# Router and experts' first product in three passes of rounded halves

### What does this kernel compute?

```python
# 8 batches of 128 tokens, D = 256; 8 experts of 16 inner units
x = x + xattn(layernorm(x), ctx, Wq, Wk, Wv, Wo, q_norm_w, k_norm_w, pos, pos2)
xn = layernorm(x)
logits = einsum('bth,eh->bte', xn, router_w)        # 8 columns
weights = softmax(logits)
top_w, top_idx = top_k(weights, 2)
gate = weights * sum(one_hot(top_idx, 8), axis=-2)
h = einsum('bth,eih->beti', xn, down_w)             # 128 columns
out = einsum('beth,bte->bth', einsum('beti,ehi->beth', silu(h), up_w), gate)
x = x + out
```

### What does the change do?

```diff
--- before.py
+++ after.py
@@ -152,6 +152,10 @@
         aT_lo = sb("aT_lo", [P, REP, P], F32R)
 
         x2T = sb("x2T", [P, DT, P])
+        x2T_hi = sb("x2T_hi", [P, DT, P], F32R)
+        x2T_lo = sb("x2T_lo", [P, DT, P], F32R)
+        ffn_hi = sb("ffn_hi", [P, DT, NE + EI], F32R)
+        ffn_lo = sb("ffn_lo", [P, DT, NE + EI], F32R)
         xT_whole = x2T
         lmax = sb("lmax", [P, 1])
         lexp = sb("lexp", [P, NE])
@@ -228,6 +232,8 @@
         s_wo = sem("projected")
         s_x2 = sem("residual_added")
         s_x2Tps, s_x2T = sem("x2T_in_psum"), sem("x2T_made")
+        s_x2lo = sem("x2T_lo_made")
+        s_fhi, s_flo = sem("ffn_hi_made"), sem("ffn_lo_made")
         s_h, s_lmax, s_lbias, s_lact = (sem(n) for n in ("h_in_psum", "logit_max", "logit_bias", "ffn_activated"))
         s_silu, s_gate, s_f = sem("ffn_silu"), sem("ffn_gated"), sem("ffn_gate_steps")
         s_agTps, s_agT = sem("agT_in_psum"), sem("agT_made")
@@ -503,6 +509,14 @@
                     scale_probs(g)
                     q_scale(g + 1)
                     return
+                if n == 5:
+                    pool.wait_ge(s_fhi, 1)
+                    g_.tensor_tensor(ffn_lo[:, :, :], ffn_in_w[:, :, :], ffn_hi[:, :, :].bitcast(F32),
+                                     ALU.subtract).then_inc(s_flo, 1)
+                if s == 2 and 1 <= b < B:
+                    pool.wait_ge(s_x2T, g - s)
+                    g_.tensor_tensor(x2T_lo[:, :, :], x2T[:, :, :], x2T_hi[:, :, :].bitcast(F32),
+                                     ALU.subtract).then_inc(s_x2lo, KV)
                 if n + 1 < GROUPS:
                     q_add(g + 1)
                 if n < GROUPS - 1:
@@ -694,7 +708,8 @@
                     experts_act(g - s)
                 if s == 2 and 1 <= b <= B:
                     act.wait_ge(s_x2Tps, g - s)
-                    copy(x2T[:, :, :].rearrange("p t n -> p (t n)"), ps_tr[:, 0:D]).then_inc(s_x2T, KV)
+                    copy(x2T[:, :, :].rearrange("p t n -> p (t n)"), ps_tr[:, 0:D])
+                    copy(x2T_hi[:, :, :].rearrange("p t n -> p (t n)"), ps_tr[:, 0:D]).then_inc(s_x2T, KV)
                 for h in range(REP):
                     if n < GROUPS:
                         if h % 2 == 0:
@@ -736,6 +751,9 @@
                 if n in w_late:
                     for c in w_late[n]:
                         split_w(c)
+                if n == 4:
+                    act.wait_ge(s_small, 32)
+                    copy(ffn_hi[:, :, :], ffn_in_w[:, :, :]).then_inc(s_fhi, 1)
                 if s == 3 and b + 2 < B:
                     act.wait_ge(s_kvps, g - s + KV + 3)
                     act.wait_ge(s_ctx, (g - s + 2 * KV) * 4)
@@ -1595,11 +1613,11 @@
                     else:
                         pe.wait_ge(s_silu, g - s - KV)
                     if b == 1:
-                        pe.wait_ge(s_small, 32)
-                    pe.wait_ge(s_x2T, g - s)
+                        pe.wait_ge(s_flo, 1)
+                    pe.wait_ge(s_x2lo, g - s)
                     for t in range(DT):
-                        ins = t_.matmul(ps_kv[:, 0:NE + EI], x2T[:, t, :], ffn_in_w[:, t, :],
-                                        start=t == 0, stop=t == DT - 1)
+                        ins = three(ps_kv[:, 0:NE + EI], x2T_hi[:, t, :], x2T_lo[:, t, :],
+                                    ffn_hi[:, t, :], ffn_lo[:, t, :], t == 0, t == DT - 1)
                     ins.then_inc(s_h, KV)
 
             run_slots(pe, slot)
```

### Where does the old version spend its time?

How to read it: one execution, slowest core, us unless ns; L and a number is a source line. 1 busy time by engine, 2 the same in 40 slices (tenths; PEclk the granted TensorE clock), 3 DMA queues, 4 the chain that set the end, 5 groups by cost and what they waited for, 6 DMA issues and landing times.

```text
span 319.6 us, 6659 instructions
## 1 busy us (share of the span) xinstructions
PE 308.8 (97%) x1920; PEld 263.5 (82%) x1920; DVE 282.9 (89%) x623; ACT 242.0 (76%) x877; POOL 226.1 (71%) x351
## 2 busy tenths in 40 slices
PE   7997999999999999999999999999999999999984
PEld 7474778888888888889888888889888898887773
DVE  4799998999989998899889998899889998889874
ACT  3798898768787777678886777688876777787841
POOL 5899969888878788487784788577794885464301
PEclk9999999999999999999999999999999999999998
DMA  7902221201000100001000100001000010001001
GB/s 251 327 4 68 101 82 68 67 16 35 1 2 17 47 5 1 0 19 51 0 1 4 32 33 0 0 16 49 0 0 0 2 31 2 0 3 34 2 0 33
DMA packets 7225, 11.23 MB, mean 35 GB/s; under 512 B 928, under 2 KB 5536, under 8 KB 7200
## 3 DMA queue, kind: packets, MB, share of 16 engines
q1 hardware_dynamic: 6480, 9.55, 9.0%
q0 software_dynamic: 288, 1.05, 1.0%
q10 hardware_dynamic: 432, 0.33, 0.3%
HBM read 9.88 MB, written 1.05 MB: 34 GB/s over the span
## 4 chain that ended last, share of the span: by engine, by line
PE 78%; DVE 10%; issue 4%; ACT 3%; POOL 3%; DMA 1%; DVEq 0%; SPq 0%; POOLq 0%; ACTq 0%
PE ps_tr L1262 9%; PE ps_pT L1262 7%; PE ps_o L1257 5%; PE ps_s L1257 4%; PE ps_s L1259 4%; PE ps_o L1259 4%; PE ps_o L1258 4%; PE ps_s L1258 4%; PE ps_q L1257 4%; PE ps_kv L1257 4%; PE ps_kv L1259 4%; PE ps_kv L1258 4%; PE ps_q L1259 4%; PE ps_q L1258 4%; PE ps_pT L1258 4%
## 5 line engine op out<-in xcount | busy, mean ns | idle before, releaser
L702 ACT ACTIVATE probs<-ps_s,sbias,qscale 128x256 f32<-128x256 f32 x116 | 64.2, 561 | 35.1 <-DVE sbias L974 35.0
L832 DVE TENSOR_TENSOR pT_lo<-ps_pT,pT_hi 128x512 fp32r<-128x512 f32 x64 | 43.5, 683 | 5.8 <-ACT pT_hi L567 5.7
L567 ACT ACTIVATE pT_hi<-ps_pT 128x512 fp32r<-128x512 f32 x64 | 38.0, 598 | 7.7 <-PE ps_pT L1262 7.5
L264 POOL TENSOR_TENSOR qrot<-qprod 128x256 f32<-128x256 f32 x31 | 22.9, 738 | 29.3 <-DVE qprod L866 28.9
L1262 PE MATMUL ps_pT<-ident,probs 128*128 128x128 f32 x256 | 38.3, 273 | 1.2 <-DVE probs L1003 0.5
L1257 PE MATMUL ps_s<-kT_lo,qT_hi 128*128 128x256 f32 x128 | 38.7, 302 | 0.1
L866 DVE TENSOR_TENSOR qprod<-ps_q,q_tab 128x1024 f32<-128x1024 f32 x31 | 37.8, 1221 | 0.9 <-PE ps_q L1282 0.2
L472 POOL TENSOR_TENSOR probs<-probs,rsums_pool 128x512 f32<-128x512 f32 x31 | 32.8, 1059 | 8.1 <-DVE rsums_pool L1214 8.1
L967 DVE TENSOR_REDUCE ps_o<-ps_s 128x2 f32<-128x512 f32 x58 | 37.4, 688 | 0.5 <-PE ps_s L1259 0.4
L1262 PEld LDWEIGHTS ps_pT<-ident,probs 128*128 128x128 f32 x256 | 30.6, 140 | 8.1 <-issue 1.3
L1259 PE MATMUL ps_s<-kT_hi,qT_hi 128*128 128x256 f32 x128 | 36.0, 281 | 0.0
(11 more groups left out here) (246 smaller groups left out, 993.1 us busy)
## 6 DMA issues: line engine op xcount, KB each, us to landing
w_raw<-in_weights SPq DMA_DIRECT2D x9, 512.0 KB, 3.5
x_ln<-in_x SPq DMA_DIRECT2D x8, 128.0 KB, 2.3
w_hi<-in_weights POOLq DMA_DIRECT2D x2, 512.0 KB, 6.1
x_res<-in_x SPq DMA_DIRECT2D x8, 128.0 KB, 2.0
out<-later_tokens SPq DMA_DIRECT2D x7, 128.0 KB, 1.9
ctx_raw<-in_ctxT SPq DMA_DIRECT2D x6, 128.0 KB, 2.1
w_raw<-in_weights SPq DMA_DIRECT2D x2, 256.0 KB, 3.9
ffn_in_w<-in_experts_in SPq DMA_DIRECT2D x1, 136.0 KB, 5.4
```

The source lines that it names most:

```text
L567: return a_.activation(dst, src, ACT.Copy)
L702: ins = a_.activation(probs[:, h, :], ps_s[h // 2][:, (h % 2) * KEYS:(h % 2 + 1) * KEYS], ACT.Exp, bias=sbias[:, h:h + 1], scale=qscale[:, ...
L832: return v_.tensor_tensor(dst, src, hi.bitcast(F32), ALU.subtract)
```

### How long did it take before?

| | |
|---|---|
| median of three runs | 321.48 us |
| the profiled execution's own time | 321.31 us |
| its span in the trace | 319.6 us |
| TensorE busy | 308.8 us, 97% of the span |
| VectorE busy | 282.9 us, 89% |
| ScalarE busy | 242.0 us, 76% |
| GpSimd busy | 226.1 us, 71% |
| chain that ended last | TensorE 78%, VectorE 10%, issue 4% |

### What was predicted before the run?

TensorE was taken to bound the steady part; six passes at 0.66 us a batch against 0.47 lose 0.19 us, 1.1 us over six batches, with other engines' work mostly hidden, above 321.31 us: 322.4 us, range 320.7 to 325.5.

### Did it help?

About level: a run takes 0.36% more time than it did.

| | before | after |
|---|---|---|
| median | 321.74 us (10 runs) | 322.66 us (10 runs) |
| ratio, 95% interval | | 1.0036 [1.0019, 1.0052] |
| the profiled execution's own time | 321.31 us | 322.35 us |
| its span | 319.6 us | 320.6 us |
| TensorE busy | 308.8 us | 309.4 us |

The kernel became slower by 0.36% by the ratio, about 1.16 us; the two medians differ by 0.92 us.

What follows compares the result with a forecast made beforehand.

Steps and rivals of the forecast that it cites:

- TensorE sets the pace: Steady part, 121 to 157 us: TensorE is busy 35.99 of 36.00 us, so what the change adds there is paid.
- The price of a narrow pass: Product into ps_kv: weight loads hold each 136-column pass to about 0.11 us, 0.66 us a batch, 1.1 us lost over six.
- a lower rate for narrow passes: Rival at ps_kv: 0.235 us a pass, 5.6 us over six batches, about 327 us; no chance of its own given.
- The other engines: ScalarE's 0.39 us copy hides in a 0.75 us wait; GpSimd's 0.74 us subtraction meets 0.64 us, 0.1 us delay mostly hidden.
- The term that was mis-sized: Splitting the weights, done once: perhaps 0.4 and 0.8 us on engines with room.

Runs made afterwards that it cites:

- the halves only: The changed kernel with its six rounded passes put back to the whole 32-bit product, copies, subtraction and weight split kept; 321.95 us beside 321.66 us, ratio 1.0012.

### Why was the prediction right, and which term it left out?

**The outcome and its cause.** The change made the kernel 0.36% slower (ratio 1.0036 [1.0019, 1.0052]): 322.66 us, where 322.4 us, a loss within half a per cent, was forecast. That forecast is 1.1 us above the 321.31 us of the profiled execution, and the measured loss is 0.92 us by the medians and 1.16 us by the ratio. The main cause is the time that TensorE's six rounded passes take in place of the product's four full-precision records, 0.19 us a batch in six batches, 1.14 us. It is shown twice, by the distance in the trace from the product of the first batch to that of the sixth. With all of the change but the passes it was 181.94 us (181.90 before), and the time had a ratio of 1.0012 [0.9995, 1.0029] to before. With the passes and none of the added work per batch on ScalarE and GpSimd, the distance was 182.86 us, against 182.85 us in the change. The agreement of the totals is closer than the sum earns: it left out a wait of 0.21 us that comes once, and the times of whole executions also hold what TensorE's clock does at the very end, which differs between executions and is told under the things I had not expected.

**TensorE sets the pace.** This was read from its 35.99 busy us in a window of 36.00 before the change. It held: in the changed kernel the window shows 36.00 of 36.00, and the loop became longer by the time that was added to TensorE.

**The price of a narrow pass.** The forecast argued that by its columns a pass of 136 columns would take 0.063 us, but that each brings a weight load and would be held at about 0.11 us. The six passes stepped by 0.11 us. The forecast had no row for that figure: it named steps of 0.12 us and none under it, and with 0.12 us a pass the same sum gives 6 x 0.12 - 0.47 = 0.25 us a batch, 1.5 us in all. A piece of the chain before the change has the figure, four transposes of 128 columns in 0.44 us, though it doesn't say which of their two operands holds them there:

```profile
158.17 0.44 PE ps_pT L1262 x4
```

That a rounded pass is held by its load, and not by a lower rate for narrow passes, was open, since both fit 136 columns. With 64 moving columns in place of 136 the step stayed at 0.11 us; with 64 stationary columns in place of 128 it fell to 0.065 us. So the stationary side set the step. That it is the load of the operand, and not the partitions written, which were halved with it, is argued and not shown. 136 columns at the rate of a 256-column pass (0.117 us) are an estimated 0.062 us, so with 64 stationary columns the moving columns may have become the limit; no run varied them there. The Trainium skill, page "TensorE: Matmul & The Clock Gate", section "LDWEIGHTS (loading the stationary operand)", puts a load at its columns divided by 1.2, in ns, which is an estimated 107 ns for 128 columns and 53 ns for 64. The trace agrees at 128, where the passes step by 0.11 us; at 64 the step of 0.065 us allows a load of 53 ns, but doesn't measure it. The same section says that the columns of the stationary operand count and not its rows; no run here varied the rows.

**Why three passes lost to a product that counts as four.** The full-precision product left two records for each half of the inner dimension of 256, four a batch, each stepping 0.12 us: the whole took 0.47 us. The rounded form needs three passes for each half, six a batch, of 0.11 us. In the other rounded products of this kernel, with 256 or 512 moving columns, a pass takes 0.12 or 0.23 us, longer than the 0.11 us to which the stationary operand holds a narrow one; at 136 columns the 0.11 us are paid, six times.

**The other engines.** The forecast had the second copy on ScalarE (0.39 us) hidden in a wait of 0.75 us, and the subtraction on GpSimd (0.74 us) nearly hidden in a wait of 0.64 us. Both held: the exponential's wait shrank to 0.54 us, the low half of the tokens was ready over 4 us ahead of the product, and with both of them but without the passes the loop lost 0.04 us over five batches.

**The term that was mis-sized.** The split of the weights into halves, done once, was said to fall on engines with room and was put at nothing. GpSimd had no room just there: the low half of the weights (0.78 us) stands ahead of the rotated queries, and TensorE waited 0.21 us for these, once. When one more subtraction of 0.74 us was put behind it, that wait grew to 0.9 us; moved to the end of the slot, both together made TensorE wait 0.95 us in the next slot. GpSimd's share of 71% over the span had hidden that around slot 5 it runs close to the chain. The term is small, 0.07% of the time.

**Against the sum of the spans.** The profiled spans differ by 1.0 us (319.6 and 320.6): the first projection began 0.62 us earlier in the changed kernel's execution (6.76 against 7.38 us, when its data came), from there to the first product it lost 0.39 us (among it that wait of 0.21 us, and a wait for weights from memory of 0.5 us in place of 0.2), 0.95 us in the five products' stretch, and 0.28 us from the sixth on, of which 0.19 us is the sixth product itself.

### What carries over to other kernels?

Before splitting a product into rounded passes, count the passes and price each by the larger of two times, that of its moving columns and that of its stationary operand; here, with 128 stationary and 136 moving columns, the second was the larger, and six passes of 0.11 us were dearer than four full-precision records of 0.12 us. Work given to an engine with a quarter of its time idle is free only where it fills a wait: read the queue at that place, for work done once as well. And when the totals of runs differ by what the start and the end bring, measure the loop between two marks in the trace.

### What did the runs show that I had not expected?

- GpSimd in slots 5 and 6 couldn't take 1.5 us of extra work at either end of slot 5 without making TensorE wait 0.9 us, though 0.4 to 0.6 us of idle time is seen ahead of single operations of it.
- The first projection began anywhere from 6.39 to 7.84 us in seven profiled executions whose code up to there is the same, and the wait for weights from memory later on was 0.2 to 0.8 us. That is as large as the effect under study, and the distance between two products is free of it: 182.82 to 182.86 us in four kernels with 128 stationary columns and six passes.
- At the very end TensorE has gaps in its work, and its granted clock differed from execution to execution: 1.00, that is 2.4 GHz, from 315.0 to 319.5 us in the changed kernel, and 0.50, that is 1.2 GHz, in the one with the halves only, after 4.18 busy us in the 5 us before in both. From the sixth product to the end the first took 52.33 us and the second 52.75 us, though the first has the dearer product. So part of the ratio of 1.0012 measured without the passes may be this.
- The granted clock averaged over each execution shows how often that happened. It was 0.989 or 0.990 in 12 of the 34 executions of the kernel before that were timed beside the experiments, and in 6 of 12 with the halves only. It was 0.997 or more in all 10 of the changed kernel and in all 13 others with six passes of 128 stationary columns. At the lower value the kernel before took 321.9 us in the median, at 0.997 or more 321.2 us. Compared at 0.997 or more alone, the changed kernel is 1.5 us above before (322.66 and 321.19 us), near the 1.14 us of the passes and the 0.21 us of the single wait together, and the halves alone are 0.5 us above (five executions, from 320.99 to 321.97 us). So the 0.36% may understate what the change costs at an equal clock. The two sides of this comparison weren't timed side by side, and why the changed kernel was never seen at the lower average stays open.
